# First attention of a sandwich kernel: scores turned, maxima as rows of the contraction, f32r parts in strips

**Profiler page.** How to read it: one execution, slowest core, us unless ns; L and a number is a source line. 1 busy time by engine, 2 the same in 40 slices (tenths; PEclk the granted TensorE clock), 3 DMA queues, 4 the chain that set the end, 5 groups by cost and what they waited for, 6 DMA issues and landing times.

```text
span 1514.1 us, 31474 instructions
## 1 busy us (share of the span) xinstructions
PE 1395.4 (92%) x9254; PEld 997.5 (66%) x9254; DVE 1135.0 (75%) x4287; ACT 1171.8 (77%) x3138; POOL 419.1 (28%) x446
## 2 busy tenths in 40 slices
PE   1898988988899999999999999999979999999994
PEld 1666665666566666666666666666668777777783
DVE  2799888888677776777777777767635888888886
ACT  1788887888698888888888888888747777777772
POOL 3010010110033333333333333333313332333323
PEclk9999999999899999999999999999979999999997
DMA  5434434446000000000000000000013112112210
GB/s 94 60 50 48 57 53 46 57 53 96 21 8 8 6 1 7 7 7 7 7 7 7 0 7 7 7 7 0 1 34 81 43 50 55 53 43 52 56 29 14
DMA packets 57837, 47.24 MB, mean 31 GB/s; under 512 B 3580, under 2 KB 48182, under 8 KB 57782
## 3 DMA queue, kind: packets, MB, share of 16 engines
q1 hardware_dynamic: 57782, 46.58, 17.5%
HBM read 38.04 MB, written 8.52 MB: 31 GB/s over the span
## 4 chain that ended last, share of the span: by engine, by line
PE 66%; issue 15%; DMA 6%; DVE 5%; POOL 3%; ACT 2%; SPq 2%; POOLq 0%; DVEq 0%; ACTq 0%
PE bank L772 10%; PE bank L783 9%; PE bank L648 7%; PE bank L678 7%; PE bank L668 7%; PE bank L638 5%; DMA work<-qk_parts 5%; PE bank L691 4%; PE bank L629 4%; PE bank L659 4%; PE bank L630 4%; PE bank L657 4%; SPq L256 2%; POOL shared L335 1%; DVE hid_lo L1290 1%
## 5 line engine op out<-in xcount | busy, mean ns | idle before, releaser
L358 POOL TENSOR_TENSOR shared<-shared,rblk 128x384 f32<-128x384 f32 x256 | 212.2, 829 | 489.6 <-DVE rblk L1201 489.6
L870 ACT ACTIVATE shared<-bank,nmax 128x256 f32<-128x256 f32 x512 | 217.0, 488 | 39.0 <-DVE nmax L1104 38.1
L1004 ACT ACTIVATE bank<-bank,vcols 128x512 f32<-128x512 f32 x256 | 171.5, 670 | 83.3 <-PE bank L772 81.7
L1104 DVE TENSOR_REDUCE nmax<-bank 128x2 f32<-128x512 f32 x256 | 174.7, 683 | 53.9 <-PE bank L511 53.7
L1290 DVE TENSOR_TENSOR hid_lo<-bank,hid_hi 128x512 fp32r<-128x512 f32 x256 | 166.3, 686 | 64.3 <-ACT hid_hi L1011 59.3
L521 PE MATMUL bank<-ident,shared 128*128 128x128 f32 x1024 | 161.2, 281 | 9.3 <-ACT hTres L849 8.8
L1206 DVE COPY shared<-bank 128x384 f32<-128x384 f32 x256 | 142.1, 555 | 35.2 <-PE bank L668 35.1
L1011 ACT CAST hid_hi<-bank 128x512 fp32r<-128x512 f32 x256 | 147.6, 614 | 0.0
L380 POOL TENSOR_TENSOR acc<-acc,rr 128x512 f32<-128x512 f32 x56 | 72.9, 1302 | 263.5 <-DVE rr L1307 263.5
L511 PE MATMUL bank<-work 96*128 (+1 forms) x512 | 102.1, 281 | 39.4 <-DMA work<-qk_parts 27.1
L668 PE MATMUL bank<-ident,shared 128*128 128x128 f32 x768 | 133.4, 283 | 3.2 <-POOL shared L358 1.8
(11 more groups left out here) (155 smaller groups left out, 3221.0 us busy)
## 6 DMA issues: line engine op xcount, KB each, us to landing
work<-gates_t SPq DMA_DIRECT2D x64, 256.0 KB, 3.3
work<-qk_parts SPq DMA_DIRECT2D x192, 64.0 KB
qk_parts<-shared SPq DMA_DIRECT2D x16, 384.0 KB, 2.5
fin<-in_L_ffn_w SPq DMA_DIRECT2D x16, 256.0 KB, 2.8
xres<-in_L_attn_x SPq DMA_DIRECT2D x4, 512.0 KB, 6.5
out<-fin SPq DMA_DIRECT2D x8, 256.0 KB, 2.5
wqkvo<-in_L_ffn_Wq SPq DMA_DIRECT2D x1, 512.0 KB, 8.7
wqkvo<-in_L_ffn_Wk SPq DMA_DIRECT2D x1, 512.0 KB, 9.9
```

Source lines behind the costliest of these rows:

```text
L358: nc.gpsimd.tensor_tensor(pr, pr, rblk[:, p % 2, t, :].unsqueeze(2).broadcast_to([P, 3, P]), ALU.mult).then_inc(b_pn, 1)
L870: last = nc.scalar.activation(prob[:, k % 4, i, :], SB[score_bank(k)][:, i * S:(i + 1) * S], ACT.Exp, bias=nmax[:, k % 4, i:i + 1], scale=1.0)
L1004: nc.scalar.activation(HB[c][:, :], HB[c][:, :], ACT.Gelu_apprx_tanh, bias=vcols[:, b1_at:b1_at + 1], scale=1.0).then_inc(c_gelu, 1)
L1104: nc.vector.tensor_reduce(nmax[:, k % 4, :], SB[score_bank(k)][:, :].rearrange("p (i t) -> p i t", i=ST), X_AXIS, ALU.max, negate=True).th ...
```

**Timings so far.**

| | us |
|---|---|
| median of three runs | 1508.18 |
| lowest and highest run | 1504.93, 1510.55 |
| the profiled execution's own time | 1515.89 |
| its span in the trace | 1514.1 |
| TensorE matmul busy in the span | 1395.4 (92%) |
| VectorE busy | 1135.0 (75%) |
| ScalarE busy | 1171.8 (77%) |
| GpSimd busy | 419.1 (28%) |
| mean granted TensorE clock | 0.982 |

**Computes.**

```python
def _L0_attn_ref(x, w_qkv, w_out):          # b, s, e = 16, 256, 128; H, D = 16, 8
    qkv = jnp.einsum('bse,ef->bsf', x, w_qkv)
    qkv = qkv.reshape(b, s, 3, H, D).transpose(2, 0, 3, 1, 4)
    q, k, v = (qkv[0], qkv[1], qkv[2])
    scores = jnp.einsum('bhsd,bhtd->bhst', q, k) * (1 / sqrt(D))
    attn = jax.nn.softmax(scores, axis=-1)
    out = jnp.einsum('bhst,bhtd->bhsd', attn, v)
    out = out.transpose(0, 2, 1, 3).reshape(b, s, e)
    return jnp.einsum('bse,ef->bsf', out, w_out)

x = x + _layernorm(_L0_attn_ref(_layernorm(x), w_qkv, w_out))
x = x + _layernorm(_L0_ffn_ref(_layernorm(x), ...))   # second attention and experts
return x
```

**Change tried.** q and k are split into two f32r parts (high and low) instead of three bf16 ones, and three pairs of parts are stacked instead of six: 24 rows for a head. Four heads stand in four strips of 32 partitions, and four stacked buffers take the place of two. Each head's scores are computed twice. The first time (`a_rows`) rows are queries, two heads in a pair of PSUM banks, and VectorE reduces them to maxima. The maxima are split into two parts on GpSimd, turned by TensorE, copied by VectorE, and put by DMA into rows 24 and 25 of the strips, against rows of ones. The second time (`a_columns`) rows are keys and the contraction has 26 rows, so that the maximum is already subtracted; one exponential over two heads (128x1024) writes the turned probabilities straight to SBUF. The turned scores have one pair of banks. The turning of the probabilities and its copies are gone. The maxima's work runs one batch ahead of the exponentials; the values are copied by ScalarE into two buffers, the first normalization is applied by GpSimd, the last by ScalarE with the addition on GpSimd. The loops over the batches are unrolled.

```diff
-PART_PAIRS = ((0, 0), (1, 1), (0, 1), (1, 0), (0, 2), (2, 0))
+PART_PAIRS = ((0, 0), (0, 1), (1, 0))
...
+        twin = [ctx.enter_context(nc.psum_tensor(f"twin{i}", [P, 1024], F32)) for i in range(3)]
...
-        parts = shared[:, 3072:3072 + 3 * S].bitcast(BF16).rearrange("p (r s) -> p r s", r=3)
+        parts = over("parts", shared_at + 2048 * 4, [P, 2, 2 * S], F32R)
...
+        stk = over("stk", work_at, [P, NBUF, 2, H1 // 4, S], F32R)
...
+            def stack(n):
...
+                sp.wait_ge(a_parts, n + 1)
+                for a in range(2):
+                    for r, pair in enumerate(PART_PAIRS):
+                        sp.dma_start(qk_dram[n % 2, a, r].rearrange("q g s -> g q s"), parts[:, pair[a], a * S:(a + 1) * S]
+                                     .bitcast(F32)).then_inc(a_scr, 16)
...
+                sp.wait_ge(a_scr, SCRATCHED * (n + 1))
+                for a in range(2):
+                    for j in range(STRIPS):
+                        src = qk_dram[n % 2, a, :, j * D1:(j + 1) * D1].rearrange("r d g s -> r d (g s)")
+                        sp.dma_start(stk[j * STRIP:j * STRIP + SROWS, n % NBUF, a, :, :].bitcast(F32), src).then_inc(a_stk[n % NBUF], 16)
+
+            def max_rows(n, half):
+                sp.wait_ge(a_nmT, 2 * n + half + 1)
+                for part in range(2):
+                    dst = stk[SROWS + part:P:STRIP, n % NBUF, 0, half * 2:half * 2 + 2, :].bitcast(F32)
+                    src = nmT[part * 4 * GH:(part + 1) * 4 * GH, half, :]
+                    sp.dma_start(dst, src).then_inc(a_mr[half], 16)
...
+            stack(0)
+            for b in range(-1, NB):
+                if b >= 0:
+                    max_rows(b, 1)
+                if b + 2 < NB:
+                    stack(b + 2)
+                if b + 1 < NB:
+                    max_rows(b + 1, 0)
...
+            def a_rows(n, k):
                 if k == 0:
-                    pe.wait_ge(a_stk, b * STACKED + STACKED)
...
+                    pe.wait_ge(a_stk[n % NBUF], STACKED * (n // NBUF + 1))
+                if n * NP + k >= 2:
+                    pe.wait_ge(a_max, n * NP + k - 1)
                 for i in range(ST):
+                    for t in range(2):
+                        j = 2 * (k % 2) + t
+                        last = nc.tensor.matmul(SR2[k % 2][:, t * 512 + i * S:t * 512 + (i + 1) * S],
+                                                head(n % NBUF, 0, k // 2, j, SROWS, i * P, P),
+                                                head(n % NBUF, 1, k // 2, j, SROWS, 0, S), start=True, stop=True)
                 last.then_inc(a_s, 1)
...
+            def a_columns(n, k):
+                if k % 4 == 0:
+                    pe.wait_ge(a_mr[k // 4], 32 * (n + 1))
+                if n * NP + k >= 1:
+                    pe.wait_ge(a_exp, n * NP + k)
+                for i in range(ST):
+                    for t in range(2):
+                        j = 2 * (k % 2) + t
+                        last = nc.tensor.matmul(SC[:, t * 512 + i * S:t * 512 + (i + 1) * S],
+                                                head(n % NBUF, 1, k // 2, j, MROWS, i * P, P),
+                                                head(n % NBUF, 0, k // 2, j, MROWS, 0, S), start=True, stop=True)
+                last.then_inc(a_st, 1)
...
+            for b in range(-1, NB):
+                for k in range(NP):
+                    if b >= 0:
+                        a_columns(b, k)
+                    if b + 1 < NB:
+                        a_rows(b + 1, k)
+                    if k == 0:
...
+                        if b + 2 < NB:
+                            a_project_qk(b + 2)
...
+                    if k >= 3 and k % 2 == 1 and b >= 0:
+                        a_values(b, (k - 3) // 2)
...
+            def a_exp_of(n, k):
+                act.wait_ge(a_st, n * NP + k + 1)
...
+                nc.scalar.activation(probT[:, slot:slot + 2, :, :].rearrange("p h j s -> p (h j s)"), SC[:, :], ACT.Exp
+                                     ).then_inc(a_exp, 1)
...
-                    nc.vector.tensor_reduce(nmax[:, k % 4, :], SB[score_bank(k)][:, :].rearrange("p (i t) -> p i t", i=ST),
-                                            X_AXIS, ALU.max, negate=True).then_inc(a_nmax, 1)
...
+                nc.vector.tensor_reduce(dst, SR2[k % 2][:, :].rearrange("p (t i s) -> p t i s", t=2, i=ST), X_AXIS, ALU.max,
+                                        negate=True).then_inc(a_max, 1)
```

More of the change, by code:

```diff
@@ L67, in sem @@
             return ctx.enter_context(nc.semaphore(name))
-        bank = [ctx.enter_context(nc.psum_tensor(f"bank{i}", [P, 512], F32)) for i in range(8)]
+        twin = [ctx.enter_context(nc.psum_tensor(f"twin{i}", [P, 1024], F32)) for i in range(3)]
+        bank = [twin[i // 2][:, i % 2 * 512:(i % 2 + 1) * 512] for i in range(6)]
+        bank += [ctx.enter_context(nc.psum_tensor(f"bank{i}", [P, 512], F32)) for i in range(6, 8)]
         xres = sb("xres", [P, NT * P])
@@ L241, in _ @@
             sp.dma_start(vrows[R_B2:R_B2 + NE, :], b2).then_inc(s_vec, 16)
-            def stack(n, j, first):
+            def stack(n):
+                if n >= 2:
+                    sp.wait_ge(a_stk[(n - 2) % NBUF], STACKED * ((n - 2) // NBUF + 1))
                 sp.wait_ge(a_parts, n + 1)
[L248 to L256, removed]
+                for a in range(2):
+                    for r, pair in enumerate(PART_PAIRS):
+                        sp.dma_start(qk_dram[n % 2, a, r].rearrange("q g s -> g q s"), parts[:, pair[a], a * S:(a + 1) * S]
+                                     .bitcast(F32)).then_inc(a_scr, 16)
+                if n < NBUF:
+                    sp.wait_ge(s_zero, n + 1)
+                else:
+                    sp.wait_ge(a_st, (n - NBUF + 1) * NP)
+                sp.wait_ge(a_scr, SCRATCHED * (n + 1))
[9 more added lines that the diff above has]
+                    sp.dma_start(dst, src).then_inc(a_mr[half], 16)
             def expert_weights(n):
@@ L320, in _ @@
             pool.wait_ge(s_cst1, 3)
[L321 to L335, removed]
+            for j in range(NBUF):
+                nc.gpsimd.memset(stk[:, j, 1, :, :].bitcast(F32), 1.0).then_inc(s_zero, 1)
@@ new lines, in a_norm_x, with a_max_parts @@
+            def a_norm_x(n):
+                pool.wait_ge(a_rstd[0], n + 1)
+                if n >= 1:
+                    pool.wait_ge(a_xT_ps, n)
+                for i in range(ST):
+                    t = n * ST + i
+                    last = nc.gpsimd.tensor_scalar(xh[:, i, :], xres[:, t * P:(t + 1) * P], mv3[:, 0, i, 0:1], rstd3[:, 0, i:i + 1],
+                                                   ALU.subtract, ALU.mult)
+                last.then_inc(a_xh, 1)
+            def a_max_parts(n, half):
+                pool.wait_ge(a_max, n * NP + 4 * half + 4)
+                if n >= 1:
+                    pool.wait_ge(a_nm_ps, 2 * n - 1 + half)
+                m = 4 * GH
+                nc.gpsimd.tensor_tensor(nmp[:, half, 0:m], nm[:, half, :], one[:, :].broadcast_to([P, m]), ALU.mult).then_inc(a_nmh, 1)
+                pool.wait_ge(a_nmh, 2 * n + half + 1)
+                nc.gpsimd.tensor_tensor(nmp[:, half, m:2 * m], nm[:, half, :], nmp[:, half, 0:m], ALU.subtract).then_inc(a_nmp, 1)
@@ new lines, in a_add_y @@
+            def a_add_y(n):
+                pool.wait_ge(a_yn, n + 1)
+                tiles = xres[:, n * S:(n + 1) * S].rearrange("p (i d) -> p i d", i=ST)
+                nc.gpsimd.tensor_tensor(tiles, tiles, tmp[:, ST:2 * ST, :], ALU.add).then_inc(a_ydone, 1)
+            a_norm_x(0)
+            a_norm_x(1)
+            for b in range(-1, NB):
+                if b + 1 < NB:
+                    a_max_parts(b + 1, 0)
+                if b + 3 < NB:
+                    a_norm_x(b + 3)
+                if b >= 1:
+                    a_add_y(b - 1)
+                if b + 1 < NB:
+                    a_max_parts(b + 1, 1)
@@ L337, in expert_weights @@
+            a_add_y(NB - 1)
             def expert_weights(n, rest_only):
@@ L473, in _, with head, a_turn_x @@
             pe.wait_ge(s_wa, 32)
-            def a_turn_x(b):
-                pe.wait_ge(a_xh, b + 2)
+            def head(buf, a, g, j, rows, at, size):
+                return stk[j * STRIP:j * STRIP + rows, buf, a, g, at:at + size]
+            def a_turn_x(n):
+                pe.wait_ge(a_xh, n + 1)
+                if n >= 1:
+                    pe.wait_ge(a_parts, n)
+                if n >= 4:
+                    pe.wait_ge(a_yn, n - 3)
                 for i in range(ST):
-                    last = nc.tensor.transpose(VX[:, (ST + i) * P:(ST + i + 1) * P], xh[:, i, :], ident[:, :])
+                    last = nc.tensor.transpose(MB[:, i * P:(i + 1) * P], xh[:, i, :], ident[:, :])
@@ L480, in a_turn_x, with a_project_qk @@
                 last.then_inc(a_xT_ps, 1)
-            def a_project_qk(n, start):
+            def a_project_qk(n):
                 pe.wait_ge(a_xT, n + 1)
```

(257 more changed lines are left out.)

233 lines of the change are left out of this document (82 added, 151 removed).

**Forecast.** Turns at one pair of banks for turned scores set 16.5 us a batch, stacking 15.5; 16 batches save 6.3 us each, 100 us, the extra slot costs some 13, a quicker first stack returns a few: 1418 us (1385 to 1465).

**Outcome.** Change in run time: +10.4%.

The changed kernel takes 1665.78 us (median of four runs, 1661.4 to 1667.7) against 1509.29 us for the kernel before on the same chip: a ratio of 1.104 (95% interval 1.101 to 1.107). It is 156 us slower.

What follows compares the result with a forecast made beforehand.

Steps and rivals of the forecast that it cites:

- The exponentials and maxima: First attention: an exponential over 1,024 columns was put at about 1.1 us, a maximum at about 1.25 us.
- The store put at 5 us and the loads at 6 us: Stacking through DRAM: the store doubles from 2.5 us; the loads gain from rows of 4 KB instead of 512 B.
- The loop: Stacking in the first attention: store, loads, and projection and splitting ahead of them, 15.5 us a batch.
- the other limit of 16.5: One pair of banks for turned scores: eight steps, 15 us a batch, plus 1 to 2 for values and projections.
- Projection and splitting: Work ahead of the store and loads in the stacking of each batch, put at 4.5 us.
- The way to the other side: Loads landing on 24 partitions run no faster, stacking takes 27 us a batch, about 1580 us; chance of slower 0.08.
- The extra slot: One added slot of the first attention in which only maxima are made, put at some 13 us.
- The steps of turned scores and exponential: First attention: exponential (1.1 us) and four matmuls (0.6 us, 0.2 us hand-over) take turns, 1.9 us for each of eight.

**Why the prediction was wrong.**

The forecast was 1418 us (1385 to 1465), 100 us faster than before, with 0.90 on faster; the kernel took 1665.8 us against 1509.3, 156 us slower. The main cause is the shape of the new transfers between SBUF and DRAM. They run on few of the 16 DMA engines and lie in a loop that each batch has to close before the next can go on. With the same bytes put into a shape with a larger common factor on both sides, and nothing else changed, the kernel took 1513.8 us instead of 1665.8.

- **The exponentials and maxima, put at 1.1 and 1.25 us.** Right: 1.02 and 1.22 us. What the change removes was also read rightly; over the whole first attention ScalarE went from 306 us of busy time (40 to 408 us of the kernel before) to 200 us (68 to 556 us of the changed one), VectorE from 318 to 203.
- **The store put at 5 us and the loads at 6 us: the step that failed.** The stores took 10.8 us and the loads with what follows them 13.9 us. The sum scaled the old store by its bytes and the old loads by the length of their rows. It took for granted that a DMA spreads over the same engines. The share of busy DMA engines, 0.23 for the stores and 0.16 for the loads, shows that it didn't; in the wide shape the stores took 4.2 us at 0.55.
- **The loop ended in the wrong place.** It was closed at the stack, "15.5 us, hardly below" the other limit of 16.5. Two things were left out: the maxima's rows, issued on the same in-order queue behind eight loads and landed 7.4 us later, and the turned scores that must have them before the next projection. Projection and splitting took 6.9 us from the start of the turned scores (223.5 to 230.4) where 4.5 was put: 4.9 us in TensorE's order, then a maximum of 1.2 us and the splitting's 0.6 us on VectorE. In all 31.6 us in that round and 31.0 in the mean, where 16.5 was forecast. With the maxima's rows on GpSimd's queue alone the kernel took 1657.8 us, with the stacking one batch earlier alone 1665.3, with both 1540.8: two paths of equal length, and only cutting both opened the loop.
- **The way to the other side was named, with the right member and a price too low.** It had slow loads, 27 us a batch and 1580 us. The cause given was the 24 partitions that a load lands on. That was not what made them slow: the wide shape lands on the same 24 partitions in the same eight transfers and was fast.
- **The extra slot, put at 13 us, cost 28.** The first exponential started at 68.1 us instead of 40.3, because that slot has the same loop. With wide transfers it started at 45.1 us.
- **TensorE's pace was forecast at the clock of the kernel before.** The steps of turned scores and exponential were put at 1.9 us, 16.5 us a batch. With the maxima's rows on GpSimd's queue and the stacking one batch earlier there were stretches in which TensorE was busy 21.1 of 22.0 us at a clock of 0.50. This term is hidden in the measured result, where the loop is longer. With wide transfers a batch took 22.2 us in the mean, 19.2 where the loop closed and 25.0 where TensorE was busy nearly throughout at 0.55; these two terms are read from the trace as the reason why 152 us came back and not 250, and no run took them apart. The low clock is not the cause of the slowdown: with the score matmuls over all 128 partitions (which makes each score a sum over four heads) the clock rose from 0.64 to 0.80 and the kernel still took 1663.3 us.

**What to carry to other kernels.**

A reshaped DMA is priced by how many engines it will run on, not by its bytes or row lengths alone. Compare the slowest dimensions of its two sides: the same 768 KB of stores took 10.8 us with 4 and 128 there and 4.2 us with 128 and 128. Look at the DMA share beside the GB/s in the windows view, where 74 GB/s at a share of 0.23 is a narrow transfer and not a busy memory. When work is pipelined over batches through DRAM, walk the loop once all the way round, through every transfer on the same in-order queue, to the instruction that lets the next round start. Where two waits end at nearly the same time, neither fix alone need show anything (here 8 us and none, and 125 us together); try them together before either is dropped.

**What the runs showed of the hardware.**

In these runs the granted clock didn't go with TensorE's busy time alone. In the kernel with the maxima's rows on GpSimd's queue and the stacking one batch earlier, which has score matmuls over 24 and 26 rows of the array, TensorE was busy 283 of 300 us at a clock of 0.57; with the same score matmuls issued over 128 rows the clock was 0.95 at 243 of 300 us busy. The kernel before, with 96-row scores and full-size turnings, had 0.98 at 264 of 300. In the run over 128 rows the values were others too: q was scaled by a power of two and each score was a sum over four heads. Rows read, rows at work and these values were changed together, and which of them counts was not told apart. The Trainium skill, "TensorE: Matmul & The Clock Gate", section "Part 1: The HAM clock gate (the "warmup" mystery)", says that the slow clock is the default and that activity releases it. A stretch with TensorE busy 21.14 of 22.00 us at 0.50 isn't explained by busy time, and here the measurement decides.

Issuing took longer on a queue with transfers still to move: the six stores took 3.75 us to issue in the changed kernel, and 8.5 to 9.2 us in that kernel with 128-row scores, where they followed the loads of the batch before at once; there the third to the fifth took some 2 us each, instead of 0.5.
